# Shared chunks cut in halves of 64 rows and spread over the tiles, with 60 products that nothing reads

### Which function is being tuned?

```python
h = jnp.maximum(_layernorm(x), 0.0)
agg = segment_sum(h[dst] * edge_weight[:, None], src, num_segments=6250)
x = x + jnp.einsum('nd,od->no', agg, w0)
h = jnp.maximum(_layernorm(x), 0.0)
msgs = (h @ w1)[dst] * edge_weight[:, None]
x = x + jax.nn.relu(segment_sum(msgs, src, num_segments=6250))
```

### Which lines change?

38 shared chunks per layer become 24, in each of which the first and the last 64 rows may belong to different tiles. Each is summed as two products of 64 rows per block of columns (eight in place of four) into two banks, and VectorE adds the two banks separately. Four of the 24 come first in each layer; the other 20 are taken one in each of the first 20 tiles, after the sixth of the tile's own chunks, with a buffer of their own that GpSimd fills after the third group of four gathers of a round. The 13 batches of the diagonal's count now stand among the first 4 chunks and the first 9 of tile 0, and the diagonal's first selection in tile 0 comes later. The layout of the sort is computed in halves, with one more matrix product; the table has 7 instead of 8 groups of 128 chunks. At the end of the sort, after ScalarE has copied the last block's records, TensorE makes 60 products of 128x512 that nothing reads, ahead of turning the table.

The core of the diff:

```diff
+IDLE_ROUNDS = 15
...
-OVER = 38
+FIRST = 4
+SPREAD = 20
+OVER = FIRST + SPREAD
+EXTRA_AT = 5
+HALF_LOG = CHUNK_UNITS_LOG - 1
+HALF_UNITS = 1 << HALF_LOG
+HP = P // 2
 DIAG = 52
...
+                def extra(n):
+
+                    wait_alone(pool, ly.extra_staged, n + 1)
+                    g.indirect_dma_start(extra_rows[:], None, hidden_dram[ly.n],
+                                         bass.IndirectOffsetOnAxis(ap=staged_index[:, U:U + 1], axis=0))\
+                        .then_inc(ly.extra_gathered, 16)
+
+                def rounds(lo, hi, with_extra):
+                    with pool.Fori(lo, hi) as it:
+                        for h in range(PARTS):
+                            part(it, h)
+                            if with_extra and h == 2:
+                                extra(it)
+                if spread:
+                    extra(0)
+                    rounds(1, SPREAD, True)
+                    rounds(SPREAD, chunks // U, False)
+                else:
+                    rounds(1, chunks // U, False)
...
+            pe.wait_ge(units_out, 2 * BLOCKS)
+            with pe.Fori(0, IDLE_ROUNDS):
+                for _ in range(4):
+                    mm(bank[7][:], ident[:], wt[0][:, 0, :], start=True, stop=True)
...
-            def over_chunk(ly, c, j, b4, uses):
+            def over_chunk(ly, c, j, b2, uses):
 
                 wait_chunk(ly, c, j, uses)
-                if not isinstance(c, int) or c >= 4:
-                    pe.wait_ge(ly.added, c - 3)
-                sum_chunk(ly, bank[4 + b4], j, True, True)
+                for h in range(2):
+                    if not isinstance(c, int) or c >= 2:
+                        pe.wait_ge(ly.added, c * 2 + (h - 3))
+                    half_of(ly, h, b2, rows[j], sel[:, j, :]).then_inc(ly.half_summed if h == 0 else ly.summed, 1)
+
+            def half_of(ly, h, b2, gathered, selected):
+
+                part = slice(h * HP, h * HP + HP)
+                for q in range(KB):
+                    done = mm(bank[4 + 2 * b2 + h][:, q * P:(q + 1) * P], gathered[part, q * P:(q + 1) * P],
+                              selected[part, :], start=True, stop=True)
+                return done
+
+            def extra_chunk(ly, n, b2):
+
+                pe.wait_ge(ly.extra_sel_ready, n + 1)
+                pe.wait_ge(ly.extra_gathered, n * 16 + 16)
+                for h in range(2):
+                    pe.wait_ge(ly.added, n * 2 + (2 * FIRST + h - 3))
+                    half_of(ly, h, b2, extra_rows, extra_sel).then_inc(ly.extra_half if h == 0 else ly.extra_summed, 1)
...
-                    for c in range(OVER):
-                        over_chunk(ly, c, c % U, c % 4, c // U)
-                        if ly is layer[0] and c in BATCH_AT:
-                            diag_batch(BATCH_AT.index(c))
-
-                    def span(t, k, it):
+                    for c in range(FIRST):
+                        over_chunk(ly, c, c % U, c % 2, c // U)
+                        if ly is layer[0]:
+                            diag_batch(c)
+
+                    def span(t, k, it, with_extra):
                         for i in range(SLOTS):
-                            j, more = (OVER + i) % U, (OVER + i) // U
-                            wait_chunk(ly, t * SLOTS + (OVER + i), j, t + more)
+                            j, more = (FIRST + i) % U, (FIRST + i) // U
+                            wait_chunk(ly, t * SLOTS + (FIRST + i), j, t + more)
                             if i == 0 and (not isinstance(t, int) or t >= 2):
                                 pe.wait_ge(ly.aggt_ready, t - 1)
                             sum_chunk(ly, bank[k], j, i == 0, False)
+                            if ly is layer[0] and isinstance(t, int) and t == 0 and i + FIRST < BATCHES:
+                                diag_batch(i + FIRST)
+                            if i == EXTRA_AT and with_extra:
+                                extra_chunk(ly, t, k)
                             if i == PRODUCT_AT and (not isinstance(t, int) or t >= 1):
                                 for q in range(KB):
                                     product_part(ly, t - 1, 1 - k, q)
                         sum_diag(ly, t, k, it, False)
-                    span(0, 0, 0)
-                    span(1, 1, 0)
-                    with pe.Fori(1, BODIES) as it:
-                        for k in range(2):
-                            span(it * 2 + k, k, it)
-                    span(TILES - 1, 0, BODIES)
+                    span(0, 0, 0, True)
+                    span(1, 1, 0, True)
+                    for lo, hi, with_extra in ((1, SPREAD // 2, True), (SPREAD // 2, BODIES, False)):
+                        with pe.Fori(lo, hi) as it:
+                            for k in range(2):
+                                span(it * 2 + k, k, it, with_extra)
...
+            def select_extra(ly, n):
+                if not isinstance(n, int) or n >= 1:
+                    wait_alone(dve, ly.extra_summed, n)
+                v.tensor_scalar(extra_sel, iota[:], local_row[:, bass.ds(n + FIRST, 1)],
+                                weight[:, bass.ds(n + FIRST, 1)], ALU.is_equal, ALU.mult)\
+                    .then_inc(ly.extra_sel_ready, 1)
+
+            def add_extra(ly, n, b2, where):
+                for h in range(2):
+                    dve.wait_ge(ly.extra_half if h == 0 else ly.extra_summed, n + 1)
+                    wait_alone(dve, ly.added, n * 2 + (2 * FIRST + h))
+                    at = acc[:, bass.ds(where[h], D)]
+                    v.tensor_tensor(at, bank[4 + 2 * b2 + h][:], at, ALU.add).then_inc(ly.added, 1)
+
+            def add(ly, c, b2, where):
+                for h in range(2):
+                    dve.wait_ge(ly.half_summed if h == 0 else ly.summed, c + 1)
+                    if not isinstance(c, int) or c >= 1 or h:
+                        wait_alone(dve, ly.added, c * 2 + h)
+                    at = acc[:, bass.ds(where[h], D)]
+                    v.tensor_tensor(at, bank[4 + 2 * b2 + h][:], at, ALU.add).then_inc(ly.added, 1)
...
+                    select_extra(ly, 0)
+                    if ly is layer[0]:
+                        diag_tiles()
+                        diag_batch(0)
+                        diag_batch(1)
+                    else:
                         dve.wait_ge(acc_zeroed, TILES)
-                    for first in range(0, OVER, 10):
-                        n = min(10, OVER - first)
-                        where = places_of(first, n)
-                        for i in range(n):
-                            c = first + i
-                            if ly is layer[0] and c == 0:
-                                diag_tiles()
-                            if ly is layer[0] and c + 2 in BATCH_AT:
-                                diag_batch(BATCH_AT.index(c + 2))
-                            add(ly, c, c % 4, where[i])
-                            select(ly, c + U, c % U)
-                    if ly is layer[0]:
-                        dve.wait_ge(diag_counted, BATCHES)
-                        take_diag()
-                    dve.wait_ge(ly.added, OVER)
-
-                    def span(t, k, it, more=True):
+                    where = places_of(0, 2 * FIRST)
+                    for c in range(FIRST):
+                        add(ly, c, c % 2, where[2 * c:2 * c + 2])
+                        select(ly, c + U, c % U, SPREAD)
+                        if ly is layer[0]:
+                            diag_batch(c + 2)
+
+                    def span(t, k, it, with_extra, more=True):
                         for i in range(SLOTS):
+                            if ly is layer[0] and isinstance(t, int) and t == 0 and i + FIRST + 2 < BATCHES:
+                                diag_batch(i + FIRST + 2)
                             if more:
-                                select(ly, t * SLOTS + (OVER + U + i), (OVER + i) % U)
-                            if i == DIAG_SEL_AT:
+                                select(ly, t * SLOTS + (FIRST + U + i), (FIRST + i) % U, SPREAD)
+                            if i == EXTRA_AT and with_extra:
+                                place = places_of(t * 2 + 2 * FIRST, 2)
+                                add_extra(ly, t, k, place)
+                                if not isinstance(t, int) or t + 1 < SPREAD:
+                                    select_extra(ly, t + 1)
+                            if i == SLOTS - 2 and ly is layer[0] and isinstance(t, int) and t == 0:
+                                dve.wait_ge(diag_counted, BATCHES)
+                                take_diag()
+                            if i == (SLOTS - 2 if isinstance(t, int) and t == 0 else DIAG_SEL_AT):
                                 select_diag(ly, t, k)
                             if i == AGG_AT and (not isinstance(t, int) or t >= 1):
+                                wait_alone(dve, ly.added, t * 2 + 2 * FIRST if with_extra else 2 * OVER)
```

(105 more changed lines are left out.)

230 lines of the change are left out of this document (119 added, 111 removed).

### Where does the old version spend its time?

How to read it: one execution, slowest core, us unless ns; L and a number is a source line. 1 busy time by engine, 2 the same in 40 slices (tenths; PEclk the granted TensorE clock), 3 DMA queues, 4 the chain that set the end, 5 groups by cost and what they waited for, 6 DMA issues and landing times.

```text
span 2584.6 us, 54438 instructions
## 1 busy us (share of the span) xinstructions
PE 2329.2 (90%) x17917; PEld 2064.8 (80%) x17917; DVE 1236.3 (48%) x2916; ACT 422.3 (16%) x1553; POOL 1839.9 (71%) x1913
## 2 busy tenths in 40 slices
PE   3688888499999999999999978999999999999998
PEld 1588887498888888888888868888888888888887
DVE  6799998554344444444444436333333333333332
ACT  2476776001111111111111100000000000000000
POOL 2077777677777777777777747777777777777775
PEclk9698999699999999999999989999999999999999
DMA  5322321478888888888888858787887888777886
GB/s 147 126 90 81 93 79 41 106 231 267 265 259 259 262 269 258 260 261 267 260 259 262 265 182 218 246 248 247 251 253 246 246 251 254 246 246 248 251 252 186
DMA packets 218030, 564.67 MB, mean 218 GB/s; under 512 B 41843, under 2 KB 55112, under 8 KB 217978
## 3 DMA queue, kind: packets, MB, share of 16 engines
q0 software_dynamic: 138592, 431.99, 55.7%
q1 hardware_dynamic: 68234, 121.11, 13.7%
q10 hardware_dynamic: 11152, 10.88, 1.3%
HBM read 499.47 MB, written 53.47 MB: 214 GB/s over the span
## 4 chain that ended last, share of the span: by engine, by line
PE 44%; POOL 18%; issue 15%; DMA 11%; DVE 9%; ACT 1%; DVEq 1%; POOLq 0%; SPq 0%; ACTq 0%
PE bank L780 30%; POOL row_ring L607 15%; DMA row_ring<-hidden,staged_index 10%; PE bank L820 9%; POOL sorted_units L593 3%; PE bank L737 2%; PE bank L797 1%; DVE work L1069 1%; DVE hid L1146 1%; DVE work L1075 1%; DVE stats L913 1%; DMA wt<-in_w 1%; DVE acc L935 1%; DVE row_ring L1045 1%; ACT work L1379 1%
## 5 line engine op out<-in xcount | busy, mean ns | idle before, releaser
L607 POOL DMA_INDIRECT row_ring<-hidden,staged_index x1644 | 1561.8, 950 | 531.9 <-issue 463.5
L780 PEld LDWEIGHTS bank<-work,row_ring 128*128 128x128 f32 x13152 | 1516.2, 193 | 171.2 <-issue 119.7
L780 PE MATMUL bank<-work,row_ring 128*128 128x128 f32 x13152 | 1552.0, 278 | 96.6 <-DMA row_ring<-hidden,staged_index 77.5
L1124 DVE TENSOR_SCALAR work<-iota,local_row,weight 128x128 f32<-128x128 f32 x1644 | 600.3, 370 | 1164.5 <-PE bank L780 1159.3
L593 POOL DMA_INDIRECT sorted_units<-row_ring,dest_now x221 | 264.6, 1197 | 175.7 <-ACT dest_now L1369 110.4
L820 PE MATMUL bank<-wt,hid 128*128 128x512 f32 (+1 forms) x784 | 358.9, 601 | 17.7 <-DVE hid L1146 17.1
L1418 ACT COPY staged_index<-row_index 128x4 int32 (+1 forms) x412 | 78.1, 191 | 1503.7 <-PE bank L780 1502.2
L820 PEld LDWEIGHTS bank<-wt,hid 128*128 128x128 f32 (+1 forms) x784 | 141.0, 190 | 169.7 <-issue 155.4
L737 PE MATMUL bank<-work 125*128 125x104 f32 x1700 | 225.9, 292 | 37.5 <-ACT work L1379 21.6
L737 PEld LDWEIGHTS bank<-work 125*128 125x128 f32 x1700 | 213.2, 205 | 40.6 <-DVE work L1075 23.2
L1379 ACT ACTIVATE work<-work,row_ring 125x52 f32<-125x52 f32 x850 | 203.7, 324 | 82.4 <-DVE work L1069 82.4
(11 more groups left out here) (137 smaller groups left out, 603.0 us busy)
## 6 DMA issues: line engine op xcount, KB each, us to landing
row_ring<-hidden,staged_index POOLq DMA_INDIRECT x1644, 4.1
xin<-in_x SPq DMA_DIRECT2D x96, 256.0 KB, 3.4
hidden<-hid SPq DMA_DIRECT2D x96, 256.0 KB, 3.0
xin<-hidden SPq DMA_DIRECT2D x96, 256.0 KB, 5.1
x<-xin SPq DMA_DIRECT2D x48, 256.0 KB
xin<-x SPq DMA_DIRECT2D x48, 256.0 KB, 4.7
out<-xin SPq DMA_DIRECT2D x48, 256.0 KB, 3.6
acc<-zeros ACTq DMA_DIRECT2D x17, 625.0 KB
```

What stands on the lines that cost most here:

```text
L607: g.indirect_dma_start(rows[j][:], None, hidden_dram[ly.n], bass.IndirectOffsetOnAxis(ap=staged_index[:, j:j + 1], axis=0))\
L780: done = mm(at[:, q * P:(q + 1) * P], rows[j][:, q * P:(q + 1) * P], sel[:, j, :], start=(first and (last or q == 0)), stop=(last and (fir ...
L1124: v.tensor_scalar(sel[:, j, :], iota[:], local_row[:, bass.ds(c, 1)], weight[:, bass.ds(c, 1)], ALU.is_equal, ALU.mult).then_inc(ly.sel_re ...
```

### How fast was the old version?

| | us |
|---|---|
| time, median of 3 runs | 2587.33 (2584.3 to 2588.59) |
| time of the profiled execution | 2586.62 |
| its span in the profile | 2584.6 |
| PE busy | 2329.2 (90%) |
| POOL busy | 1839.9 (71%) |
| DVE busy | 1236.3 (48%) |
| gathers, L607 POOL, 1644 of them | 1561.8 busy, 950 ns each, 463.5 of idle before them put to "issue" |
| scatters, L593 POOL, 221 of them | 264.6 busy |

### What was predicted before the run?

GpSimd's issue of gathers was taken to set the pace in both layers, with TensorE close behind. 2587.3 - 35 + 5 + 1.5 + 24 gave about 2583, taken as 2582 us, with 2569 to 2598 in 8 of 10.

### Did it help?

The kernel now needs 0.97% more time.

The changed kernel takes 2613.3 us (median, 2608.4 to 2615.0) against 2587.7 us before: 1.0097 of the time, with a 95% interval of 1.0084 to 1.0111. It was forecast at 2582 us with a range to 2598 us, so it is slower where a small gain was expected. So compare their ratios, and not their times.

A forecast was written before the change was run, and what follows sets the result against it.

The forecast's parts named there:

- The gathers: Both layers: GpSimd's gather issue sets the pace at 1.25 us each; 14 fewer per layer, 28 in all, give -35 us.
- The tiles with an extra chunk: Tiles with a shared chunk: TensorE needs 20.9 us against GpSimd's 21.25, so GpSimd still sets the pace, 0.3 us to spare.
- The way that was named to the slow side: 40 tiles with an extra: TensorE sets the pace, half a microsecond more each, about 2600 us; slower by over 0.2%: 0.25.
- The 60 products: End of the sort: 60 unread products take 55.5 us, end near 502.7, delay the table's turning 25 us; net +24 us.
- the longer layout: Layout of the sort, computed in halves: adds about 1 or 2 us, entered as +1.5 us.
- The opening of layer 0: First tile: batches of about 1 us put TensorE some 10 us behind for 20 tiles; full ring stalls GpSimd, about +5 us.

### Why the prediction missed

**The main cause.** The kernel was forecast 5 us faster and is 25.6 us slower. Two losses, of 20 and 40 us, outweigh the 35 us that 28 gathers less save. The first was forecast; of the second only 5 us were.

The first loss: the 60 unread products run for 51.7 us where the table is ready after about 30, so that everything behind starts late. Without them the kernel took 1.0019 of the time before instead of 1.0097, 20 us less, and the first gather came 21 us sooner.

The second loss, which the prediction missed: the opening of layer 0 loses 40 us, and more than half of that is TensorE at half clock. When 7 and 9 further unread products filled its two waits of 6.2 and 7.1 us, 14 us of work more, the granted clock was 1.00 in place of 0.50, and the stretch from the first gather of layer 0 to the first of layer 1 fell from 1078.5 to 1054.7 us. That is 24 of the 40. Another 9 are the wait for the diagonal's first rows and the half clock behind it: taking the diagonal's weights five chunks sooner, on top of the 7 and 9 products, brought 1054.7 to 1045.6 us. The last 7 us (to 1056.0 - 17.5 = 1038.5) are likely the work that is packed into the first tile, as the gathers still waited 3.24 and 2.87 us for the ring there; no run took that away by itself.

**The gathers: right.** It was said that GpSimd sets the pace at 1.25 us per gather and that 28 less save 35 us. Layer 1 shows it alone: 1009.9 us in place of 1027.2, 17.3 for 14 gathers. In the five variants of the changed kernel, whose layer 1 holds the same work, it was 1010 to 1013 us. Layer 0 issues 14 less as well, but its opening lost more than that.

**The tiles with an extra chunk: the pace right.** It was said that a shared chunk in halves costs 1.8 us and that GpSimd keeps the pace with 0.3 us to spare. At full clock both halves together took 1.71 us, and from 600 to 1000 us GpSimd issued 319 gathers against 320 before. The way that was named to the slow side, TensorE setting the pace in these tiles, did not happen. It was also said that TensorE could not catch up in these tiles and would stall GpSimd now and then. That was wrong: behind 602 us no gather of layer 0 waited longer than 0.43 us, where 0.30 is usual.

**The 60 products: the mechanism right, the size somewhat high.** It was said that they delay the turning of the table, +24 us, with 1.5 us more for the longer layout. The first gather moved by 23.3 us instead of 25.5. Taking the products out of the changed kernel gave 20 us back, and adding them to the kernel before cost it 16 us (a ratio of 1.0062). They were a little faster than priced (0.86 us each, not 0.92) and began 2.7 us later in the profiled execution.

**The opening of layer 0: wrong, and this is the step that failed.** It was said that TensorE falls some 10 us behind in the first tile, at about 1 us per batch of the diagonal's count, and that the full ring costs about 5 us. It cost 40. The batches and chunks were priced at the full clock, from rows read at a granted clock of 1.00. In the changed kernel a batch took 1.78 to 1.94 us, a chunk 2.04 and a shared chunk in halves 3.09, all at 0.50.

What the old order did for the clock had been lost from sight. The kernel before also came out of the sort at 0.50, and after a short rise behind the turning of the table it was at 0.50 as its first chunk began. It then ran four full chunks on end (32 MATMUL instructions in 5.93 us), and the clock rose to 1.00 in the last of them, at 491 us. A wait of 4.43 us for VectorE followed, and from 498 to 501 us the clock was at 0.50 once more, as TensorE worked through two chunks (16 instructions in 3.63 us) behind the first batch. From 502 to 540 us it was at 1.00, while each batch was followed by two or three full chunks. In the changed kernel TensorE finds 0.50 as well, as it waits 6.2 us ahead of the first chunk. It then does one chunk in halves, waits 7.1 us for VectorE to prepare the batches, and from there on alternates batches and chunks one to one. Under that mix the clock stayed at 0.50 for 50 us of unbroken work. It was at 1.00 from 572.5 us on, when the last batch was over (570 us) and chunks ran on end. With 11 of the 13 batches left out, chunks ran on end behind the second batch, and the clock was back by 525 us, about 8 us behind that batch. That the old order of chunks and batches would have kept the clock is argued from these traces, and no run changed it alone; what the runs show is that the clock comes back when the waits are filled.

**The wait for the diagonal's rows: not in the sum.** The diagonal's weights are now taken after the fifteenth chunk of tile 0, and only then may its rows be fetched, which TensorE needs a chunk later. It stood idle for 6.92 us, its clock fell (0.52 from 582.5 to 587.5 us), and the gathers had a gap of 11.69 us behind it. That TensorE would have to wait there could be read from the order in the diff.

### What carries over to other kernels?

Price work that is moved behind a wait by the clock it will find there: read what runs ahead of it, and whether the engine is at half clock when it arrives. A stretch of unread work that is to bridge a wait has to end before the wait does; here 7 and 9 products in the two short waits right before the work were worth 24 us, and 60 in the long wait ahead of them overran it and cost 20. Nor did the clock last that they left: it was 1.00 behind the 60, and 0.50 again after the next wait of 6.2 us. When an early phase is thinned out to save on the pacing engine, look at what it was hiding: here it hid 13 us of batches and the fetch of the diagonal's rows.

### What did the runs show of the hardware?

**A mix of products that keeps either clock.** Halves of 64 rows, batches of 49 columns and single chunks ran one after the other with TensorE busy 10.00 of 10 us. Where this began at 0.50 it stayed at 0.50 for 50 us, in the changed kernel (520 to 570 us) and in the one without the 60 products (500 to 550 us). Where it began at 1.00 it stayed at 1.00, in the three kernels with the 7 and 9 products (520 to 546 us in one, with 93 MATMUL instructions in 10 us). TensorE: Matmul & The Clock Gate in the Trainium skill (section "What's actually happening") says that "the default state is throttled, and activity releases the throttle". The fall in waits of 6.2 and 6.9 us and the return under full chunks agree with that; the 50 us at 0.50 with the engine shown as busy throughout do not.

**Two gathers that take three times as long.** In the changed kernel as before, two gathers stretch while VectorE makes the two large products of the diagonal's table, both inputs in SBUF (timeline, changed kernel):

```profile
513.25 2.81 DVE L1256 TENSOR_TENSOR work<-work,iota 128x2548 f32<-128x2548 f32 x1
513.50 3.38 POOL L628 DMA_INDIRECT row_ring<-hidden,staged_index  x1 [0.30 <-issue]
516.09 2.81 DVE L1259 TENSOR_TENSOR work<-work,weight 128x2548 f32<-128x2548 f32 x1
517.19 2.53 POOL L628 DMA_INDIRECT row_ring<-hidden,staged_index  x1 [0.30 <-issue]
```

They took 3.38 and 2.53 us against 0.95 elsewhere, 4 us together on the engine that sets the pace. In the kernel before it was 3.10 and 2.53 us, beside the same two operations. SBUF — State Buffer in the Trainium skill (section "Who interferes with whom") says that such an operation of VectorE contends with an instruction of GpSimd that reads SBUF, as it takes the read side of a port pair that the two share, and infers that the issue of transfers, which writes, is not held up by it. A gather here also reads its row numbers from SBUF (staged_index in the row), so the long gathers agree with the first part. Whether the writing is held up too cannot be told from these rows, and no run took either operation away.

**The end of the sort varies.** In the profiled executions that had the 60 products, these began between 439.6 and 449.9 us, right at the end of TensorE's part of the sort. With them that end sets the first gather (495.6 to 506.0 us); without them the last scatter does (481.9 to 484.7). The spread of the timed runs fits that: 25 us in 10 runs with filled waits, the 60 products and the early diagonal, 11 us in 10 with filled waits and the 60, 6 us in 10 without the 60, and 2.5 us in 4 with filled waits and without the 60. No run shows why the end of the sort varies.
